# Key loads of the second cross attention ahead of weight loads, and one set of statistics for nested norms

**Trace summary.** How to read it: one execution, slowest core, us unless ns; L and a number is a source line. 1 busy time by engine, 2 the same in 40 slices (tenths; PEclk the granted TensorE clock), 3 DMA queues, 4 the chain that set the end, 5 groups by cost and what they waited for, 6 DMA issues and landing times.

```text
span 521.4 us, 8540 instructions
## 1 busy us (share of the span) xinstructions
PE 435.7 (84%) x3313; PEld 343.5 (66%) x3313; DVE 357.7 (69%) x896; ACT 209.4 (40%) x409; POOL 102.0 (20%) x104
## 2 busy tenths in 40 slices
PE   1999999999999983226799754999997888999994
PEld 0887788888888872113334433777775545899994
DVE  5585989968766326898712383788886685876772
ACT  3554523416222011223010284788873133356660
POOL 4144098540000000000100431353510100000000
PEclk9999999999999997558899988999999998999997
DMA  8970200000002009950620999338408100019800
GB/s 270 353 199 1 82 0 2 0 1 0 2 1 80 2 5 380 375 208 1 242 71 12 208 372 224 83 82 197 129 1 285 40 1 1 1 54 305 289 1 21
DMA packets 38329, 59.74 MB, mean 115 GB/s; under 512 B 1144, under 2 KB 31368, under 8 KB 38288
## 3 DMA queue, kind: packets, MB, share of 16 engines
q1 hardware_dynamic: 38288, 59.18, 37.0%
HBM read 58.92 MB, written 0.26 MB: 113 GB/s over the span
## 4 chain that ended last, share of the span: by engine, by line
PE 69%; DVE 12%; issue 7%; SPq 4%; DMA 3%; ACT 3%; POOL 1%; POOLq 0%; DVEq 0%; ACTq 0%
PE bank L1680 11%; PE scores L1643 9%; PE scores L2169 6%; PE scores L1985 5%; PE bank L2015 3%; PE bank L2187 3%; PE scores L2000 2%; PE scores L1662 2%; DMA sb_xnt<-in_ctxt 2%; PE bank L2000 2%; PE scores L2187 2%; PE scores L1538 2%; SPq L384 2%; PE scores L1575 2%; PE scores L1917 1%
## 5 line engine op out<-in xcount | busy, mean ns | idle before, releaser
L575 POOL TENSOR_TENSOR sb_kd<-sb_xnt,sb_kd 64x1024 fp32r<-64x1024 f32 x16 | 38.2, 2391 | 49.6 <-ACT sb_kd L748 49.6
L767 ACT ACTIVATE sb_prob<-sb_prob,sb_nmax 128x1024 f32<-128x1024 f32 x32 | 36.7, 1148 | 16.9 <-DVE sb_nmax L1334 16.7
L1643 PE MATMUL scores<-sb_cols_hi,sb_qs 128*128 128x512 f32 x128 | 40.2, 416 | 1.1 <-ACT sb_prob L666 1.1
L519 POOL TENSOR_TENSOR sb_rstd<-sb_var,sb_half 128x2 f32<-128x2 f32 x8 | 5.6, 705 | 179.5 <-DVE sb_var L876 179.4
L664 ACT ACTIVATE sb_prob<-scores,sb_nmax 128x1024 f32<-128x1024 f32 x16 | 17.8, 1114 | 56.5 <-DVE sb_nmax L982 56.4
L1332 DVE CUSTOM_DVE_ANT_0 sb_prob<-scores,sb_maskb 128x1024 f32<-128x1024 f32 x32 | 38.9, 1214 | 0.0
L1538 PE MATMUL scores<-sb_identb 128*128 128x512 bf16 x97 | 25.5, 424 | 12.8 <-DVE sb_pt L1229 12.8
L976 DVE TENSOR_REDUCE sb_mx<-scores 128x1 f32<-128x1024 f32 x16 | 19.6, 1224 | 17.6 <-PE scores L1648 17.5
L2000 PE MATMUL scores<-sb_ident,sb_prob 128*128 128x128 f32 x128 | 20.0, 280 | 11.1 <-ACT sb_pt L740 7.7
L1680 PE MATMUL bank<-sb_pt,sb_ctx 128*128 128x256 f32 x128 | 29.0, 379 | 0.0
L1985 PE MATMUL scores<-sb_kd,sb_qd_hi 128*128 128x512 f32 x64 | 24.5, 466 | 4.7 <-DVE sb_qd_lo L1316 4.1
(11 more groups left out here) (501 smaller groups left out, 1182.2 us busy)
## 6 DMA issues: line engine op xcount, KB each, us to landing
sb_xnt<-in_ctxt SPq DMA_DIRECT2D x16, 512.0 KB, 6.7
sb_ctx<-in_ctx SPq DMA_DIRECT2D x6, 1024.0 KB, 11.3
sb_ring<-in_w1b SPq DMA_DIRECT2D x4, 1024.0 KB, 9.2
sb_ring<-in_w2b SPq DMA_DIRECT2D x4, 1024.0 KB, 9.6
sb_wA<-in_w1b SPq DMA_DIRECT2D x4, 1024.0 KB, 5.0
sb_wA<-in_w2b SPq DMA_DIRECT2D x4, 1024.0 KB, 8.1
sb_ring<-in_w2a SPq DMA_DIRECT2D x3, 1024.0 KB, 7.5
sb_ring<-in_w1a SPq DMA_DIRECT2D x2, 1024.0 KB, 7.2
```

The lines of the kernel that those rows point to most:

```text
L575: pool.tensor_tensor(kd[N:P, n % HALVES, :], kraw[N:P, n // 2 % 2, n % 2, :], kd[N:P, n % HALVES, :].bitcast(F32), ALU.subtract).then_inc( ...
L767: act.activation(smd[:, k % 2, :], smd[:, k % 2, :], ACT.Exp, bias=nmax[:, k:k + 1], scale=1.0 / 16.0, accum_out=sums[:, k, 0:1]).then_inc ...
L1643: mm(bk(j), qs[k % 2][:, part, c, :], columns[:, c, j * 512:(j + 1) * 512], start=n == 0, stop=n == 3 * KC - 1)
```

**Starting point.**

| | us |
|---|---|
| median of 3 runs | 524.17 |
| lowest and highest | 522.84, 530.72 |
| the profiled execution | 523.16 |
| its span | 521.4 |

**Task.**

```python
def _layernorm(x, axis=-1, eps=1e-05):
    m = jnp.mean(x, axis=axis, keepdims=True)
    v = jnp.var(x, axis=axis, keepdims=True)
    return (x - m) / jnp.sqrt(v + eps)

# inside _L0_xattn_ref
    xn = _layernorm(x, gamma_media, beta_media)         # x: the context
    ln = _layernorm(latents, gamma_lat, beta_lat)       # latents: already _layernorm(x)
    q = ln @ Wq + bq
    kv = jnp.concatenate([xn, ln], axis=1) @ Wkv + bkv  # 8 heads of 128, softmax, @ Wo + bo
# inside _L0_ffn_ref
    xn = (flat - mu) * jax.lax.rsqrt(var + 1e-05) * ln_scale + ln_bias   # flat: already _layernorm(x)
    x_attn = xn @ attn_w.T + attn_b + flat              # then 8 experts by position, GELU
# inside _L1_xattn_ref: 16 heads of 16, keys and values are the context, with a mask
    energy = jnp.einsum('nqhd,nkhd->nhqk', qh, kh)
    attention = jax.nn.softmax(energy / jnp.float32(EMBED ** 0.5), axis=3)
# the whole
    x = x + _L0_xattn_ref(ctx_1024, _layernorm(x, axis=-1), ...)
    x = x + _L0_attn_ref(_layernorm(x, axis=-1), ...)
    x = x + _L0_ffn_ref(_layernorm(x, axis=-1), ...)
    x = x + _L1_xattn_ref(_layernorm(x, axis=-1), ctx_1024, ctx_1024, mask_1x1xSxS2_ik1, ...)
    x = x + _L1_attn_ref(_layernorm(x, axis=-1), ...)
    x = x + _L1_ffn_ref(_layernorm(x, axis=-1), ...)
```

**Modification.** SyncE issues the query weights ahead of the first context batch. Ahead of the second cross attention it issues key pair 2 before the second context batch, and the four weight halves (1 MB each) one by one between key pairs 3 to 6. The two pairs of nested norms become `nested_norm`: one set of statistics, and for the outer norm the root of var * (1 + EPS) + EPS^2. On GpSimd the identities are made first, and the key split waits for the norm of its stage (`norm_out` 3). The evacuation of the normed latents is shared by ScalarE and VectorE, the softplus of the spectral attention's constants moves into tile 4 of the first cross attention, and the fillers are 9 (new, at the start) and 22 instead of 27.

```diff
--- before.py
+++ after.py
@@ -359,8 +359,8 @@
                 sp.dma_start(ctx(b)[:, :, :], ctx_in[b].rearrange("(k p) c -> p k c", p=P))\
                     .then_inc(sem[f"ctx{b}"], 16)
 
+            sp.dma_start(wq0, wq0_in.rearrange("(k p) n -> p k n", p=P)).then_inc(sem["wq0"], 16)
             load_ctx(0)
-            sp.dma_start(wq0, wq0_in.rearrange("(k p) n -> p k n", p=P)).then_inc(sem["wq0"], 16)
             sp.dma_start(wkt0, wkt0_in.rearrange("(h p) n -> p h n", p=P)).then_inc(sem["wkt0"], 16)
             load_ctx(1)
             sp.dma_start(rows[:, :], rows_in.partition_broadcast(P).rearrange("p a n -> p (a n)")).then_inc(sem["rows"], 16)
@@ -374,19 +374,21 @@
             for i in range(2):
                 sp.dma_start(maskb[i * N:(i + 1) * N, :].bitcast(I32), mask_in).then_inc(sem["tables"], 16)
 
-            def load_expert(n):
+            def load_expert(n, halves=(0, 1)):
 
                 w1, w2 = (w1a_in, w2a_in) if n < E else (w1b_in, w2b_in)
                 a, b = slot(slot_of(n))
 
                 i = slot_of(n)
                 s = sem["slots_c" if SLOTS <= i < SLOTS_C - 1 else f"slot{i}"]
-                sp.dma_start(a, w1[n % E].rearrange("(k p) f -> p k f", p=P)).then_inc(s, 16)
+                if 0 in halves:
+                    sp.dma_start(a, w1[n % E].rearrange("(k p) f -> p k f", p=P)).then_inc(s, 16)
                 if n == SLOTS_C - 1:
 
                     sp.wait_ge(sem["h_psum"], 2)
                     s = sem["last_w2"]
-                sp.dma_start(b, w2[n % E].rearrange("(f p) d -> p f d", p=P)).then_inc(s, 16)
+                if 1 in halves:
+                    sp.dma_start(b, w2[n % E].rearrange("(f p) d -> p f d", p=P)).then_inc(s, 16)
 
 
             sp.wait_ge(sem["q_psum"], H0)
@@ -425,13 +427,12 @@
             load_keys_d(0)
             load_keys_d(1)
             load_ctx_d(0)
+
+            load_keys_d(2)
             load_ctx_d(1)
-
-            for n in range(E, E + 2):
-                load_expert(n)
-
-            for n in range(2, 7):
+            for n in range(3, 7):
                 load_keys_d(n)
+                load_expert(E + (n - 3) // 2, ((n - 3) % 2,))
             load_ctx_d(2)
             load_keys_d(7)
             load_ctx_d(3)
@@ -473,10 +474,14 @@
                 ins.then_inc(sem["pool_step"], 1)
                 pool.wait_ge(sem["pool_step"], steps[0])
 
+            pool.memset(identb[:, :], 0.0)
+            pool.memset(ident[:, :], 0.0)
             pool.memset(half[:, :], -0.5)
-            pool.memset(ident[:, :], 0.0)
-            pool.memset(identb[:, :], 0.0)
-            pool.memset(ones[:, :], 1.0)
+            link(pool.memset(ones[:, :], 1.0))
+            for m in (identb, ident):
+                ins = pool.affine_select(out=m[:, :], in_=m[:, :], compare_op=ALU.not_equal, fill=1.0, base=0,
+                                         pattern=[[-1, P]], channel_multiplier=1)
+                ins.then_inc(sem["consts"], 1)
             pool.memset(block8[:, :], 1.0)
             pool.memset(tail[:, :], 1.0)
             pool.memset(causal_b[:, :], 0.0)
@@ -487,9 +492,10 @@
             pool.memset(signs[:, 0:1], -TWO23)
             pool.memset(signs[:, 1:3], TWO23)
             link(pool.memset(earlier[:, :, :], 1.0))
-            for m in (ident, identb):
-                pool.affine_select(out=m[:, :], in_=m[:, :], compare_op=ALU.not_equal, fill=1.0, base=0,
-                                   pattern=[[-1, P]], channel_multiplier=1)
+
+            pool.wait_ge(sem["consts"], 2)
+            pool.wait_ge(sem["var_ready"], 1)
+            pool.tensor_tensor(rstd[:, 0:T], var[:, 0:T], half[:, 0:T], ALU.pow).then_inc(sem["rstd_ready"], 1)
             link(pool.affine_select(out=tail[:, :], in_=tail[:, :], compare_op=ALU.is_ge, fill=0.0, base=0,
                                     pattern=[[-1, P]], channel_multiplier=1))
             for i in range(2):
@@ -513,10 +519,10 @@
             pool.affine_select(out=expert_rows[:, :, :], in_=expert_rows[:, :, :], compare_op=ALU.is_ge, fill=0.0,
                                base=31, pattern=[[-P, 2], [-1, P]], channel_multiplier=32).then_inc(sem["consts"], 1)
 
-            def norm_root(n):
+            def norm_root(n, width=T):
 
                 pool.wait_ge(sem["var_ready"], n + 1)
-                pool.tensor_tensor(rstd[:, 0:T], var[:, 0:T], half[:, 0:T], ALU.pow).then_inc(sem["rstd_ready"], 1)
+                pool.tensor_tensor(rstd[:, 0:width], var[:, 0:width], half[:, 0:width], ALU.pow).then_inc(sem["rstd_ready"], 1)
 
             def ctx_root(b):
                 pool.wait_ge(sem["ctx_var"], b + 1)
@@ -547,9 +553,7 @@
                     ins = pool.tensor_scalar(wint[:, o, :], w, RND, None, ALU.subtract)
                 ins.then_inc(sem["w_int"], 1)
 
-            pool.wait_ge(sem["consts"], 1)
-            norm_root(0)
-            norm_root(1)
+            pool.wait_ge(sem["consts"], 3)
             ctx_root(0).then_inc(sem["ctx_rstd"], 1)
             pool.wait_ge(sem["lat_done"], 2)
             latent_keys(0)
@@ -565,36 +569,38 @@
 
             pool.wait_ge(sem["s_ready"], TILES_A)
             pool.memset(arena_q[:, 3072:4096], 0.0).then_inc(sem["zeroed"], 1)
-            for n in range(2, 6):
-                norm_root(n)
-
-
-            pool.wait_ge(sem["rstd_ready"], 6)
+            norm_root(1)
+            norm_root(2, 2 * T)
+            norm_root(3)
+
+
+            pool.wait_ge(sem["rstd_ready"], 4)
+            pool.wait_ge(sem["norm_out"], 3)
             for n in range(TILES_D // 2):
                 pool.wait_ge(sem["kd_hi"], n + 1)
                 pool.tensor_tensor(kd[N:P, n % HALVES, :], kraw[N:P, n // 2 % 2, n % 2, :], kd[N:P, n % HALVES, :].bitcast(F32),
                                    ALU.subtract).then_inc(sem["kd_lo"], 1)
             pool.wait_ge(sem["kd_lo"], TILES_D // 2)
 
-            norm_root(6)
+            norm_root(4)
             pool.memset(arena_u[:, 0:1024], 0.0).then_inc(sem["zeroed"], 1)
-            norm_root(7)
+            norm_root(5)
 
         @block.scalar
         def _(act):
 
             act.wait_ge(sem["cols"], 16)
 
-            act.wait_ge(sem["consts"], 1)
-            act.wait_ge(sem["aux_in"], 1)
-            act.activation(tiny[:, 8:13], tiny[:, 0:5], ACT.Exp, scale=-1.0).then_inc(sem["scalar_step"], 1)
-            act.wait_ge(sem["scalar_step"], 1)
-            act.activation(tiny[:, 16:21], tiny[:, 8:13], ACT.Ln, bias=ones[:, 0:1]).then_inc(sem["scalar_step"], 1)
+            def softplus():
+
+                act.wait_ge(sem["consts"], 3)
+                act.wait_ge(sem["aux_in"], 1)
+                act.activation(tiny[:, 8:13], tiny[:, 0:5], ACT.Exp, scale=-1.0).then_inc(sem["scalar_step"], 1)
+                act.wait_ge(sem["scalar_step"], 1)
+                act.activation(tiny[:, 16:21], tiny[:, 8:13], ACT.Ln, bias=ones[:, 0:1]).then_inc(sem["scalar_step"], 1)
 
             act.wait_ge(sem["lat_psum"], 1)
-            for c in range(KC):
-                act.activation(lnt[:, c, :], bk(5)[:, c * 256:(c + 1) * 256], ACT.Identity, bias=col("bl", c),
-                               scale=col("gl", c)).then_inc(sem["lat_done"], 1)
+            act.activation(lnt[:, 0, :], bk(5)[:, 0:256], ACT.Identity, bias=col("bl", 0), scale=col("gl", 0)).then_inc(sem["lat_done"], 1)
 
             for h in range(H0):
                 act.wait_ge(sem["q_psum"], h + 1)
@@ -685,6 +691,8 @@
                     exp_a(k)
                 if k == 0:
                     lat_evac()
+                if k == 4:
+                    softplus()
                 if k in (12, 13):
                     ot_evac(0, 4 * (k - 12), 4 * (k - 11))
                 for b, f in preps(k, 1) + preps(k, 2):
@@ -865,6 +873,30 @@
 
                 v.wait_ge(sem["x_done"], added)
                 v.bn_stats(stats[:, 0, :], x[:, 0, :])
+
+            def nested_norm(src, outer, inner=None, meanwhile=None):
+
+                v.bn_stats(stats[:, 0, :], src[:, 0, :])
+                link(v.bn_stats(stats[:, 1, :], src[:, 1, :]))
+                v.bn_aggr(mv[:, 0, :], stats[:, 0, :])
+                link(v.bn_aggr(mv[:, 1, :], stats[:, 1, :]))
+                ins = v.tensor_scalar(var[:, 0:T], mv[:, 0:T, 1], 1.0 + EPS, EPS * EPS, ALU.mult, ALU.add)
+                if inner is not None:
+                    ins = v.tensor_scalar(var[:, T:2 * T], mv[:, 0:T, 1], EPS, None, ALU.add)
+                ins.then_inc(sem["var_ready"], 1)
+                norms[0] += 1
+                if meanwhile:
+                    meanwhile()
+                v.wait_ge(sem["rstd_ready"], norms[0])
+                for t in range(T):
+                    ins = v.tensor_scalar(outer[:, t, :], src[:, t, :], mv[:, t, 0:1], rstd[:, t:t + 1], ALU.subtract, ALU.mult)
+                if inner is not None:
+                    ins.then_inc(sem["norm_out"], 1)
+                    for t in range(T):
```

(20 more changed lines are left out.)

**Estimate beforehand.** The prediction took the chain of waits through three stretches (start, attention to first expert stage, second cross attention) as the bound: 3.5 + 2.2 + 9.1 - 0.7 = 14 us, 1 taken as lost, giving 511 us, range 506 to 516.

**After the run.** New time over old: 0.9755, so faster.

| | before | after |
|---|---|---|
| median us | 523.71 (4 runs) | 510.76 (4 runs) |
| lowest and highest us | 522.84, 530.72 | 508.69, 513.22 |
| profiled execution, and its span | 523.16, 521.4 | 508.69, 507.0 |

The ratio is 0.9755, with a 95% interval from 0.9721 to 0.979: 2.5% faster. The profiled execution of after was the fastest of its four.

What follows compares the result with a forecast made beforehand.

Steps and rivals of the forecast that it cites:

- The key load: Second cross attention: key loads issued near 300 us end TensorE's wait before 323.96, 7.1 us, plus about 1 us of lower clock.
- The queries starting 1 us sooner: Second cross attention: the second key pair lands earlier than 298.9, so the query copies start 1 us sooner.
- The start, 3.5 us: Kernel start to first context: transposes that began at 21.95 begin near 18.5, the context being normalised near 18.9; 3.5 us.
- The nested norm, 2.2 us: Between attention and first expert stage: one root fewer saves 2.8 us, a wider root costs 0.3, shorter filler fits; 2.2 us.
- The softplus in tile 4 of the first cross attention, minus 0.7 us: First cross attention, tile 4: the moved softplus brings table loads of 1.3 us where TensorE is nearly always busy; costs 0.7 us.

**Why the prediction was right.**

511 us was forecast, 510.76 measured. The main cause is the one it named, the key load of the second cross attention that had stood behind 4 MB of weights: 8.5 to 9.4 of the 13 us, by runs in which the load order alone was changed. Of its smaller steps one was wrong and some were off in size, and that the total came within 0.3 us is in part luck.

- **The key load.** The prediction took 7.1 us for TensorE's pause and 1 us for the clock behind it. With that order of loads alone put back into the changed kernel, the 6.93 us pause returned and the time rose to 520.12 us from 510.76; with the weight loads alone moved in the old kernel it fell from 523.41 to 514.89. So this one part is 8.5 to 9.4 of the 13 us. The profile of the kernel after shows a little less, 7.1 us: it was 4.29 us ahead at the stage's first scores and 11.40 behind the pause, at 327.8 us. Which load matters is settled as well: in the second of these the context batch stayed ahead of the key pair, and the gain was whole. By the Trainium skill, "DMA: Bandwidth & Descriptors", section "Queues, rings and completion order", descriptors are consumed in ring order on each DMA engine. The trace agrees: the key pair issued from 304.65 us on, behind the weights, landed at 321.13, and the same pair issued from 295.60 on landed at 302.80, before it was wanted at 310.88.
- **The queries starting 1 us sooner: the step that failed.** The prediction had the second key pair, "freed from the traffic behind it", land earlier and let the query copies start. It did not. From its last issue to its landing it took 10.5 us before (288.34 to 298.86) and 11.25 after (283.32 to 294.57), though the second context batch and the weights behind it were gone. TensorE's wait for the queries went from 4.1 us to 4.9. The row is of the kernel before, 285 to 330 us: what waited, for what, us in total, times, longest.

```profile
PE scores L1985 <- DVE sb_qd_lo L1316: 4.1, 1, 4.1
```

So the stage started 0.7 us later against the kernel before (a lead of 5.03 us at 277 us, 4.29 at the first scores) and not 1 us sooner. What stands behind a load did not slow it here; what stands ahead did. The same section's ring order fits this.
- **The start, 3.5 us.** At the first scores matmul 2.65 us were there. The chain had moved to the context batch, as foreseen, but that landed at 11.26 us and was normalised at 19.40, not at 18.9. In the traces, putting the query weights first was worth 2.0 us of it: with the context first again the query products began at 11.35 us instead of 9.43. A further 1.5 us came from the granted clock, which was 0.66 over the second tile's scores before and 1.00 after. The rows give a window and its length, busy time and count of PE, PEld, DVE, ACT and POOL, the granted clock, DMA share and GB/s, first of the kernel before, then of the kernel after; the second row of after's is used in the next point:

```profile
36.60:41.60 5.00, 5.00 (x17) 4.05 (x18) 1.89 (x4) 1.20 (x3) 5.00 (x4) 0.66 0.00 0
```

```profile
33.90:37.40 3.50, 3.44 (x17) 2.92 (x18) 1.91 (x4) 1.27 (x4) 3.50 (x3) 1.00 0.54 168
257.00:261.50 4.50, 4.50 (x19) 0.82 (x19) 0.00 (x0) 0.00 (x0) 0.00 (x0) 0.62 0.00 0
```

- **The nested norm, 2.2 us.** One set of statistics for two norms gave 2.33 us in the trace (a lead of 4.29 us to one of 6.62), and with the two norms put back into the changed kernel those went, at 513.02 us. The expert products right behind ran at a clock of 0.62 and gave 1.65 back, but not for the shorter filler: with 27 fillers the clock was 0.56 there, and with 22 it was 1.00 in two other kernels.
- **The softplus in tile 4 of the first cross attention, minus 0.7 us.** It cost nothing. The lead over the old kernel is 4.19 us at 60, 80, 100 and 190 us alike. The table loads fell into ScalarE's idle time, which was still 2.95 us behind them; ScalarE's timeline of after:

```profile
65.50 1.28 ACT L600 ACT_TABLE_LOAD   x1
...
67.42 1.28 ACT L670 ACT_TABLE_LOAD   x1
71.66 1.11 ACT L670 ACTIVATE sb_prob<-scores,sb_nmax 128x1024 f32<-128x1024 f32 x1 [2.95 <-DVE sb_nmax L1015]
```

- **The sum.** 8.5 to 9.4 for the loads, and 3.3 for all the rest by the changed kernel with the old load order (520.12 against 523.41 for the old kernel on the same chip): 12 to 13 us, where the sum had 14 with 1 taken off. The profiles show where luck came in. Of the 14.2 us between them, stretches at the lower clock that the kernel before had and the changed one had not are 1.5 (second tile), 1.6 and 1.5 us (in the last two stages, clocks of 0.83 and 0.76 before, 1.00 after), less the 1.65 given back in the expert products: 3.0 us net that no edit of the change was shown to cause. What is left is 11.2 us, 3 under the sum. The start was short by 0.9 and the key loads by 1, the queries' 1 us came as a loss of 0.7, and only the softplus was better, by 0.7.

**What to carry to other kernels.**

The order in which one engine issues its loads is part of the schedule: follow a pause back to the load that ended it, and look at what was issued ahead of that load and when each of the two was wanted; a prefetch of 4 MB for a later stage belongs between the small loads of this one, not ahead of them; here that was 8.5 to 9.4 us of 523. Where a chain hangs on two loads at once, as at this start, swapping them moves the wait to the other, so only part of what the first had cost comes back. Read a gain from where it arises, matmul by matmul: the two profiled totals also differ by stretches of TensorE's clock, 1.5 to 1.65 us each, that were not traced to an edit.

**What the runs showed of the hardware.**

- GpSimd's split of a key tile (64 x 1024, two SBUF inputs, 2.35 us) held VectorE's passes of 128 x 256 from SBUF to SBUF: two passes beside two splits took 4.90 us instead of 0.74, in one of the three profiles of kernels in which GpSimd did not wait for the norm ahead of its split. A copy of 128 x 512 out of PSUM was not held: in the changed kernel without that wait it took 0.69 us from 290.11 us on, inside two splits that ran from 289.55 to 294.21. By the Trainium skill, "SBUF — State Buffer", section "Who interferes with whom", the two engines share a port pair that is an exclusive lock, so that the loser blocks rather than shares; the trace agrees, with the norm ending 0.14 us after the second split. In the profile with the 4.90 us the key tiles were copied 0.4 us sooner against the norm than in the kernel before, which brought the two together; the change's new wait keeps them apart. What that wait is worth in the median isn't settled: without it 513.55 us against 510.76, with no collision in the one profile.
- The granted clock fell to its lower level (1.2 of 2.4 GHz) at places that changed from kernel to kernel: over the second tile of the first cross attention before and not after; over the first expert products in after, in the kernel with two norms and, for 13.7 us with TensorE busy throughout, in one run of the old kernel with the weights moved and the split held back, and not in the kernel before. A short one of these cost 1.5 to 1.7 us over dense matmuls, the long one 6.5. That is as much as the smaller parts of this change gain.
- The key loads, 512 KB each to 64 partitions, moved 209 to 216 GB/s in after between 284 and 292 us at a DMA share of 1.04 to 1.05, while the weight loads between 248 and 251 us moved 374 at 1.05.
